# A two-layer graph block on eight cores: weights split head by head, one residual moved from TensorE to VectorE, and new orders

**Profile.** How to read it: one execution, slowest core, us unless ns; L and a number is a source line. 1 busy time by engine, 2 the same in 40 slices (tenths; PEclk the granted TensorE clock), 3 DMA queues, 4 the chain that set the end, 5 groups by cost and what they waited for, 6 DMA issues and landing times.

```text
span 143.7 us, 3293 instructions; the slowest of 8 cores (142.8 to 143.7 us)
## 1 busy us (share of the span) xinstructions
PE 136.5 (95%) x1016; PEld 128.7 (90%) x1016; DVE 120.7 (84%) x405; ACT 112.1 (78%) x268; POOL 55.8 (39%) x56
## 2 busy tenths in 40 slices
PE   6999799999999999999999999999999999999970
PEld 2478589999999999999999999999999999978950
DVE  2448899999989998998998499899976979666983
ACT  4574799699998999999999995999969883068210
POOL 2333999708269303497602224300361070320121
PEclk9999999999999999999999999999999999999996
DMA  5889984000000000000000000000200000000122
GB/s 98 189 231 276 286 245 108 2 0 0 5 0 2 0 5 0 2 0 0 5 2 2 0 5 0 0 2 5 68 7 0 5 0 0 0 5 28 45 73 73
DMA packets 6722, 6.37 MB, mean 44 GB/s; under 512 B 817, under 2 KB 6578, under 8 KB 6706
## 3 DMA queue, kind: packets, MB, share of 16 engines
q1 hardware_dynamic: 6706, 6.17, 16.0%
HBM read 5.12 MB, written 1.05 MB: 43 GB/s over the span
## 4 chain that ended last, share of the span: by engine, by line
PE 83%; DMA 6%; SPq 4%; issue 1%; ACT 1%; DVE 1%; POOLq 1%; POOL 0%; ACTq 0%
PE bank L477 47%; PE bank L658 16%; PE bank L495 9%; DMA z_all<-in_L_gnn_W_heads_dram 6%; PE bank L486 6%; PE bank L603 3%; SPq L247 1%; PE bank L687 1%; SPq L261 1%; PE bank L613 1%; PE bank L702 1%; SPq L255 1%; POOLq L34 1%; ACT h_f L966 0%; ACT wv_hi L944 0%
## 5 line engine op out<-in xcount | busy, mean ns | idle before, releaser
L1034 ACT ACTIVATE p_all<-z_all,negm 128x256 f32<-128x256 f32 x40 | 19.9, 504 | 0.2 <-DVE negm L1502 0.2
L1023 ACT ACTIVATE z_all<-z_all,f 128x256 f32<-128x256 f32 x40 | 17.8, 507 | 0.4 <-DVE m L1492 0.4
L1492 DVE CUSTOM_DVE_ANT_0 z_all<-bank,mask 128x256 f32<-128x256 f32 x40 | 14.5, 419 | 3.0 <-PE bank L603 1.7
L397 POOL TENSOR_TENSOR p_all<-p_all,rinv 128x512 f32<-128x512 f32 x8 | 8.7, 1097 | 18.4 <-DVE rinv L1524 18.3
L1327 DVE TENSOR_TENSOR pt_lo<-bank,pt_hi 128x512 fp32r<-128x512 f32 x17 | 11.6, 686 | 2.4 <-ACT pt_hi L1050 2.4
L477 PE MATMUL bank<-pt_hi,wh_hi 128*128 128x256 f32 x64 | 13.6, 292 | 0.0
L658 PE MATMUL bank<-wo_hi,ht_hi 128*128 128x258 f32 x64 | 13.2, 288 | 0.0
L658 PE MATMUL bank<-wo_lo,ht_hi 128*128 128x258 f32 x64 | 12.9, 283 | 0.0
L1050 ACT ACTIVATE pt_hi<-bank 128x512 fp32r<-128x512 f32 x17 | 9.9, 595 | 3.8 <-PE bank L495 3.8
L477 PE MATMUL bank<-pt_hi,wh_lo 128*128 128x256 f32 x64 | 12.7, 279 | 0.0
L1552 DVE SCALAR_TENSOR_TENSOR hh_all<-p_all,bank 128x512 f32<-128x512 f32 x16 | 10.8, 680 | 1.5 <-ACT p_all L1071 1.3
(11 more groups left out here) (186 smaller groups left out, 412.4 us busy)
## 6 DMA issues: line engine op xcount, KB each, us to landing
z_all<-in_L_gnn_W_heads_dram SPq DMA_DIRECT2D x4, 256.0 KB, 8.5
hh_all<-in_L_gnn_W_out_dram SPq DMA_DIRECT2D x1, 1024.0 KB, 9.5
x_all<-in_x_dram SPq DMA_DIRECT2D x3, 256.0 KB, 6.9
out_dram<-x_all SPq DMA_DIRECT2D x3, 256.0 KB, 2.8
wij<-in_L_gnn_W_t_dram SPq DMA_DIRECT2D x2, 256.0 KB, 4.8
w_f<-in_L_gnn_w_dram SPq DMA_DIRECT2D x2, 256.0 KB, 6.3
x_all<-in_x_dram SPq DMA_DIRECT2D x2, 128.0 KB, 2.2
p_all<-in_adj_t_dram SPq DMA_DIRECT2D x2, 128.0 KB, 3.6
```

The costliest lines, as they stand in the source:

```text
L397: nc.gpsimd.tensor_tensor(p[h], p[h], rinv[h][:, b].broadcast_to([P, NT, N]), ALU.mult).then_inc(pn_ready[h], 1)
L1023: nc.scalar.activation(z[h][:, i, :], z[h][:, i, :], ACT.Prelu, bias=f1, alpha=SLOPE).then_inc(leaky_ready[h], 1)
L1034: last = nc.scalar.activation(p[h][:, i, :], z[h][:, i, :], ACT.Exp, bias=m, accum_out=rsum[h][:, b, i, :])
L1492: last = nc.vector.tensor_tensor_reduce(z[h][:, i, :], tiles(BANK_ROWS[k][b])[:, h % 2, :], mask[:, i, :], 1.0, -3e38, ALU.add, ALU.max, m ...
```

**Timings so far.**

| | before |
|---|---|
| time, median of 3 | 145.91 us |
| the profiled execution: its own time | 145.88 us |
| the profiled execution: span of the slowest core | 143.7 us |
| spans of the eight cores | 142.8 to 143.7 us |
| mean granted TensorE clock, by core | 0.991 to 1.000 |
| TensorE busy | 136.5 us (95%), 1016 matmuls |
| VectorE busy | 120.7 us (84%) |
| ScalarE busy | 112.1 us (78%) |
| GpSimd busy | 55.8 us (39%) |

**Computes.**

```python
h = relu(layernorm(x))                         # x: 32 batches x 256 nodes x 256
x = x + deg * (h @ Wi.T + b) + adj @ (h @ Wj.T)
h = relu(layernorm(x))
# four attention heads, W_heads[h] 256x256, then one more with W_out 1024x256
Wh = h @ W
e  = leaky(f1 + f2.T); e = where(adj > 0, e, -1e9)
out = elu(softmax(e) @ Wh)                     # per head; concatenated; repeated with W_out
y = relu(out @ w1 + b1) @ w2 + b2 + out        # the feed-forward part and its residual
x = x + layernorm(y) * gamma + beta
```

**Patch.** The weights of the heads and of the output layer are split in four pieces, one for each head, where there were two pieces of two heads; one counting semaphore takes the place of a list. The residual of unit 2 (batch 2) in the feed-forward stage is added by VectorE (`ffn_residual(2)`, a sum into `y`, which the statistics then read) where TensorE had added it with a product by the identity (`add_residual(2)`); units 3 and 4 keep the product. The conversion of adjacency tile 1 goes from ScalarE to VectorE, and `adjacency_high` from VectorE to ScalarE; some further small calls move between the two and GpSimd. The order of calls, the heads' order, the waits of TensorE's list and the PSUM banks are new on all engines. The DMA list is as it was.

```diff
-        WO_CHUNKS, WV_CHUNKS = 2, 2
+        WO_CHUNKS, WV_CHUNKS = H, H
-        wv_lo, wo_lo = [sem(f"wv_lo_done{j}") for j in range(WV_CHUNKS)], [sem(f"wo_lo_done{j}") for j in range(WO_CHUNKS)]
+        wv_lo, wo_lo = sem("wv_lo_done"), sem("wo_lo_done")
-        SUMMED_FIRST = 2
+        SUMMED_FIRST = 3
...
@@ features (TensorE)
-                for j in sorted({h * WV_CHUNKS // H for h in heads_of_chunk(c)}):
-                    pe.wait_ge(wv_lo[j], 1)
+                pe.wait_ge(wv_lo, heads_of_chunk(c)[-1] + 1)
...
@@ TensorE's list, beginning
             gathered(0)
-            pe.wait_ge(degrees, 2)
             turn_h1(0)
+            spread_bias()
             spread_a(0)
-            spread_bias()
             own_products(0)
             neighbour_products(0)
+            gathered(1)
+            turn_h1(1)
+            pe.wait_ge(x1_ready, 1)
             spread_a(1)
-            pe.wait_ge(deg_b_ready, 2)
-            gathered(1)
-            pe.wait_ge(x1_ready, 1)
-            turn_h1(1)
+            pe.wait_ge(degrees, 2)
             spread_a(2)
             own_products(1)
+            pe.wait_ge(columns1_ready, 1)
+            spread_a(3)
             neighbour_products(1)
+            pe.wait_ge(columns1_ready, 2)
+            gathered(2)
+            pe.wait_ge(columns1_ready, 3)
             turn_h2(0)
...
@@ TensorE's list, end
             turn_out(2)
+            pe.wait_ge(ex_ready[4], 3)
             rows_of(2, 3)
+            add_bias(4)
+            add_bias(3)
             pe.wait_ge(hh_ready[3], 4)
-            add_residual(2)
+            ffn_hidden(2)
...
             ffn_output(2)
+            add_residual(3)
             ffn_hidden(3)
+            pe.wait_ge(y_ready, 3)
             ffn_hidden(4)
-            add_residual(3)
             ffn_output(3)
             add_residual(4)
             ffn_output(4)
...
@@ ScalarE's list, beginning
             own_scaled(1)
             wv_high(0)
+            h1t_high(1)
+            aht_high(1)
+            wv_high(1)
+            wij_high(1)
             affine_1(2, 0)
-            h1t_high(1)
             affine_1(2, 1)
-            aht_high(1)
+            wv_high(2)
             h1_high(2)
-            wv_high(1)
...
@@ VectorE's list, end
             elu_clip(4)
             elu_last(4)
+            ffn_residual(2)
             statistics_3(2)
             times_gamma(2)
             output(2)
             statistics_3(3)
+            statistics_3(4)
             times_gamma(3)
-            statistics_3(4)
+            times_gamma(4)
             output(3)
-            times_gamma(4)
             output(4)
```

More of the change, by code:

```diff
@@ L123, in gnn_block_kernel @@
         BANK_BIAS = 3
[L124 to L137, removed]
+        BANK_SPREAD = [4, 5, 0, 4]
+        BANK_H1T = [2, 7, 4, 7]
+        BANK_AH = [1, 6, 5, 6]
+        BANK_X1 = [5, 1, 4, 5]
+        BANK_H2T = [0, 5, 6, 3]
+        BANK_L2 = [0, 4, 6, 6]
+        BANK_OT = [0, 5, 5, 0, 0]
+        BANK_FF = [3, 0, 1, 7, 6]
+        BANK_Y = [4, 0, 6, 2, 3]
+        BANK_WH = [[0, 2, 6, 0], [2, 0, 0, 2], [6, 4, 6, 0]]
+        BANK_ROWS = [[6, 4, 2, 2], [7, 7, 5, 6], [5, 1, 0, 4]]
+        BANK_PT = [[7, 4, 2, 1, 0], [6, 3, 2, 4, 0], [5, 3, 6, 2, 0], [6, 3, 7, 3, 0], [3, 7, 3, 0, 4]]
+        BANK_PV = [[7, 4, 7, 5, 0], [4, 2, 3, 4, 0], [5, 2, 2, 0, 0], [6, 5, 6, 1, 0], [2, 5, 4, 5, 4]]
+        HEAD_ORDER = [[3, 1, 2, 0], [3, 1, 2, 0], [1, 2, 3, 0], [1, 0, 3, 2]]
         def tiles(k):
@@ L422, in _ @@
             rstd_1(3)
+            wv_low(0)
             rstd_2(0)
-            wv_low(0)
-            h1_low(2)
             wv_low(1)
             wij_low(1)
+            h1_low(2)
+            wv_low(2)
+            rstd_1(4)
+            wv_low(3)
+            rstd_2(1)
+            h1_low(3)
             x_plus_bias(2)
[L429 to L432, removed]
             x_plus_bias(3)
@@ L435, in _ @@
             wo_low(0)
-            normalise(3, 0)
             wo_low(1)
+            wo_low(2)
+            normalise(0, 0)
+            wo_low(3)
             rstd_2(2)
+            w1_low()
+            x1_plus_beta(0)
             rstd_2(3)
             normalise(1, 1)
+            normalise(2, 1)
             normalise(3, 1)
-            normalise(2, 1)
+            pt_low(2, 1)
             x1_plus_beta(1)
-            w1_low()
-            pt_low(2, 1)
+            normalise(0, 2)
+            w2_low()
             x1_plus_beta(2)
-            w2_low()
-            normalise(0, 2)
             ht_low(2, 1)
-            normalise(2, 2)
             out_plus_b2(0)
@@ L761, in _ @@
             neighbour_products(3)
+            pe.wait_ge(x1_ready, 3)
+            rows_of(0, 1)
             rows_of(1, 1)
-            rows_of(0, 1)
+            turn_p(1, 0)
             pe.wait_ge(wh_lo[0], 1)
-            turn_p(1, 0)
+            features(1, 1)
             pe.wait_ge(x1_ready, 4)
-            features(1, 1)
+            turn_p(2, 0)
             pe.wait_ge(z_ready[0], 2)
-            turn_p(2, 0)
             head_out(1, 0)
@@ L776, in _ @@
             pe.wait_ge(pt_lo[3], 1)
+            head_out(3, 0)
+            pe.wait_ge(pt_lo[0], 1)
             head_out(0, 0)
-            head_out(3, 0)
-            pe.wait_ge(hh_ready[1], 1)
+            pe.wait_ge(hh_ready[2], 1)
+            features(2, 1)
+            pe.wait_ge(hh_ready[3], 1)
             turn_h2(2)
             pe.wait_ge(wh_lo[1], 2)
-            features(2, 1)
-            pe.wait_ge(hh_ready[3], 1)
+            layer2(3, 0)
             layer2(1, 0)
-            layer2(3, 0)
-            pe.wait_ge(wh_lo[2], 2)
+            pe.wait_ge(h2t_lo, 3)
             features(0, 2)
             layer2(2, 0)
+            pe.wait_ge(wh_lo[0], 2)
+            rows_of(0, 2)
             turn_p(1, 1)
-            pe.wait_ge(hh_ready[0], 1)
-            rows_of(0, 2)
-            pe.wait_ge(wh_lo[0], 2)
+            layer2(0, 0)
+            pe.wait_ge(wh_lo[2], 2)
+            turn_p(0, 1)
             rows_of(1, 2)
-            layer2(0, 0)
-            turn_p(0, 1)
             pe.wait_ge(z_ready[0], 3)
@@ L798, in _ @@
             turn_p(2, 1)
+            pe.wait_ge(pt_lo[0], 2)
+            head_out(0, 1)
             pe.wait_ge(z_ready[1], 3)
-            head_out(0, 1)
             rows_of(2, 0)
+            pe.wait_ge(pt_hi[2], 2)
+            turn_p(3, 1)
             pe.wait_ge(hh_ready[1], 2)
-            turn_p(3, 1)
             head_out(2, 1)
@@ L874, in _ @@
             pe.wait_ge(f_full, 2)
+            ffn_output(1)
+            pe.wait_ge(w2h_lo, 3)
+            layer2(1, 3)
+            pe.wait_ge(y_ready, 2)
             head_out(2, 3)
-            pe.wait_ge(w2h_lo, 3)
-            ffn_output(1)
+            pe.wait_ge(hh_ready[1], 4)
             head_out(4, 2)
-            pe.wait_ge(hh_ready[0], 4)
             layer2(0, 3)
@@ L1127, in hidden_high @@
                 nc.scalar.activation(ff_s[0][:, :, n], ff[:, :, n], ACT.Copy).then_inc(f_hi, 1)
+            affine_1(0, 0)
             adjacency_full(0)
-            affine_1(0, 0)
-            adjacency_full(1)
             affine_1(0, 1)
             setup_degrees()
+            adjacency_high()
+            aht_high(0)
+            h1t_high(0)
             wij_high(0)
-            h1t_high(0)
-            aht_high(0)
             setup_bias()
@@ L1141, in _ @@
             wv_high(0)
+            h1t_high(1)
+            aht_high(1)
+            wv_high(1)
+            wij_high(1)
             affine_1(2, 0)
-            h1t_high(1)
             affine_1(2, 1)
-            aht_high(1)
+            wv_high(2)
             h1_high(2)
-            wv_high(1)
+            own_scaled(2)
             affine_2(0, 1)
             affine_2(0, 0)
-            own_scaled(2)
+            wv_high(3)
             h2t_high(0)
-            wij_high(1)
+            aht_high(2)
+            h1t_high(2)
+            w1_high()
             wo_high(0)
             wo_high(1)
-            aht_high(2)
-            h1t_high(2)
+            wo_high(2)
+            affine_1(3, 0)
+            wo_high(3)
             features_high(2, 0)
-            features_high(1, 0)
[L1159 to L1166, removed]
+            affine_2(1, 0)
+            affine_1(3, 1)
+            affine_2(1, 1)
+            features_high(0, 0)
+            h1_high_x(3)
+            own_scaled(3)
+            features_high(1, 0)
+            leaky(0, 0)
+            h2t_high(1)
+            leaky(2, 0)
+            h1t_high(3)
+            leaky(3, 0)
             leaky(1, 0)
-            h2t_high(1)
-            leaky(0, 0)
-            leaky(3, 0)
             aht_high(3)
-            h1t_high(3)
-            leaky(2, 0)
             probs(1, 0)
@@ L1179, in _ @@
             normalise(2, 0)
-            w2_high()
+            normalise(3, 0)
             pt_high(2, 0)
-            normalise(0, 0)
             elu_exp(1, 0)
             pt_high(3, 0)
+            leaky(3, 1)
```

(180 more changed lines are left out.)

44 lines of the change are left out of this document (13 added, 31 removed).

**Predicted.** TensorE, without a gap from 18.17 to 137.85 us, was taken to bound the kernel: 145.9 - 1.9 (earlier start 1.0, dropped product 0.87) + 0.3 (end) + 0.2 (middle) = 144.5 us, range 143.7 to 145.8 us.

**Outcome.** Run time went up by 0.57%.

| | before | after |
|---|---|---|
| time, median of 7 runs each | 145.71 us (145.55 to 146.0) | 146.56 us (146.09 to 146.88) |
| ratio, 95% interval | 1 | 1.0057 (1.004 to 1.0073) |
| the profiled execution: time, span of the slowest core | 145.88, 143.7 us | 146.88, 145.1 us |
| spans of the eight cores | 142.8 to 143.7 us | 143.3 to 145.1 us |
| TensorE busy, slowest core | 136.5 us, 1016 matmuls | 138.1 us, 1012 matmuls |

The kernel became slower by 0.85 us, or 0.6%. The totals don't say why: TensorE counts as more busy, with four fewer matmuls.

A forecast was written before the change was run, and what follows sets the result against it.

The forecast's parts named there:

- the start: Ahead of batch 1's own products on TensorE: an earlier copy of the turned h1 by ScalarE wins 1.0 us.
- the middle: From 30 to 40 us, VectorE and ScalarE, nearly full, are at times not ready for an earlier TensorE: 0.2 us charged.
- the product: Batch 2's residual product, dropped from TensorE's stretch without gaps: 0.87 us won.
- the end: VectorE's 0.69 us residual sum ahead of the last two units' statistics: 0.3 us charged, slack taking up part.
- the 1.18 us wait: TensorE's last sizeable gap before 18.17 us: batch 1's own products wait for ScalarE's copy of the turned h1.
- the dense stretch: TensorE from 18.17 to 137.85 us, where the chain of waits stays without a gap; 0.87 us of work to leave it.
- slack between the last two statistics: On VectorE, between unit 3's statistics at 137.85 us and unit 4's at 139.16 us: takes up part of 0.69 us.
- The rival: ScalarE and VectorE set the pace from 30 to 40 us; early start lost, TensorE gaps: near 147 us; slower 0.12.

**Why the prediction was wrong.**

The main cause of the slower time is the new order of the calls at the beginning, with two new waits between about 17 and 54 us. In the mean of the cores of one execution, the stretch from the own products of batch 1 (those of its h1 with Wi) to the first product with W_out took 36.65 us in place of 35.60. A run took each wait away:

- The turn (transpose) of batch 0's h2 was put behind the gathering product with the adjacency, right ahead of the features product that needs its copy. TensorE waited there on all eight cores, 0.42 us by the row and 0.67 us counted from the start of the call ahead of it; up to the own products of batch 2 every core lost 0.74 us. With the turn put early again, 0.42 us of it came back, and 0.23 us was lost again behind it.
- ScalarE's split of w1 was put ahead of the splits of the output weights, and it waits for the last of six small loads. Six of eight cores were idle there for 0.40 to 1.31 us, and the stretch up to the first product with W_out grew by 0.31 us in the mean and by 0.66 us on the slowest core. With w1's load counted on a semaphore of its own, all of that came back.

With a semaphore of its own for w1's load, and nothing else changed, the kernel took 146.22 us (ratio 1.002 to the kernel before, interval 1.0007 to 1.0034, against 1.0057, interval 1.004 to 1.0073); with the turn of h2 put early besides, 146.0 us (ratio 1.0007, interval 0.9996 to 1.0018). So in the time the two edits take back most of the loss, and what is left isn't clear of zero. The spans of the cores show that this isn't the whole account: their mean over all executions was 143.2 to 143.3 us before, 144.3 us after, and 143.8 us with both edits, so half of the longer span is still there. The time doesn't show it because the part of an execution that lies outside the span of its slowest core is 1.8 us in every changed kernel and 2.15 us in the kernel before; no run shows why.

Step by step. In the spans, I had the start at -1.0 us, the middle at +0.2, the product at -0.87 and the end at +0.3; measured were -0.12, +1.26, -0.55 and +0.56 (0.40 up to the end of VectorE's list, 0.16 behind it).

- **"From 18.17 us on TensorE has no gap, so the early start counts": right of the kernel before, wrong as a forecast.** The absence of gaps is a property of an order, and the order was replaced. I priced the new order in the middle at 0.2 us; from the own products of batch 1 to the end of the last product with W_out it cost 1.26 us (1.05 and 0.21). This is the step that failed, and it could be seen in the diff: the turn of h2 moved next to its reader, and the split of w1 moved ahead of work that the path needs, with a wait for loads issued last.
- **"1.0 us of the 1.18 us wait is won": wrong too, and nearly as dear.** It measured 0.12 us in the mean, and 0.03 to 0.40 us in the five other kernels with this beginning. The 1.18 us was read on core 4, the slowest of the profiled execution; the other seven waited there for 0.40 to 0.68 us. Core 4 itself did start 1.14 us sooner (17.03 against 18.17 us), but then other cores were the slowest. From the own products of batch 0 to those of batch 1 the wait is gone, and the mean went from 7.35 to 6.97 us; but the own products of batch 0 started at 10.63 us and not at 10.36. ScalarE now converts the first adjacency tile behind an affine that waits for x, and on core 7 TensorE was idle for 1.09 us ahead of the turn of the adjacency. Other kernels with this beginning have 10.29 to 10.65 us there, so this second number varies by more than it lost.
- **"The residual product takes 0.87 us out of the dense stretch": wrong as a reason.** In the old order the product ran while the softmax of the last batch kept TensorE from going on: with the product alone taken out and the sum put in on VectorE, TensorE reached the next turn 0.24 us sooner, VectorE's list ended 0.64 us later behind its input, and the kernel took 146.14 us where the kernel before took 145.80 (ratio 1.0025). A matmul that fills a wait reads as busy like any other. In the new order the stretch from the end of the products with W_out to the output product of unit 2 did become 0.55 us shorter. The bias product of unit 4 now runs behind the turn of the last rows, where the residual product had been, and no longer between the two turns of the probabilities p: the first turn of p comes 0.17 us sooner, and from there to the output product it is 3.03 us in place of 3.41.
- **"VectorE's sum costs 0.3 us at the end, as slack between the last two statistics takes up the rest": near in size by luck.** From the output product of unit 2 to the end of VectorE's list it was 0.40 us more. The slack wasn't there: in the kernel before VectorE waited for TensorE for only 0.07 us of the 1.31 us between the starts of these statistics, and with the old order kept the sum cost 0.64 us (8.39 to 9.03 us). In the new order the sum held the last statistics up by 0.04 us, and the new order itself cost the rest: TensorE's last output product starts 0.21 us later, and VectorE needs 0.15 us more behind its last statistics.
- **The rival**, which had ScalarE and VectorE set the pace and several new gaps on TensorE for 147 us, had the right kind of loss, new gaps on TensorE of 0.3 to 0.5 us and an early gain that is mostly not there, and its time was nearer to 146.56 than my 144.5. I gave it 12 in 100. Its size for the gaps was 1.5 us beyond what I charged; the middle cost 1.06 us beyond it.

What stays open: 0.56 us between the own products of batch 1 and the first product with W_out (0.33 us up to the own products of batch 2, 0.23 us behind them), and 0.22 us from there to the end of the last one, that the kernel with both waits mended still has over the kernel before. Between 30 and 35 us, on core 3, VectorE and ScalarE are full in the kernel with w1's load on its own semaphore (5.00 and 4.99 of 5 us), but they are as full in the kernel before (5.00 and 4.98), and no run isolated it.

**What to carry to other kernels.**

A busy engine without gaps tells about one order only; when a change moves calls, look at each moved call for what it now waits for, and at what stood between a producer and its reader. Work taken from the bottleneck engine is won only if nothing else would have held the engine there: find the wait that the work was hiding, by the time from the last thing that it released to the next thing that it needs. And read a wait on all cores before pricing it, since the slowest core of one execution is slowest partly because that wait was long on it.

**What the runs showed of the hardware that was not expected.**

- The landing of the same last load differs by core inside one execution: the split that waits for it started at 25.43 to 27.10 us on the six cores that were idle ahead of it, and it was there before 24.73 us on core 4. Here that wait was worth 0.40 to 1.31 us by core, and the time of an execution is that of its slowest core.
- Apart from such waits the cores agree closely: with w1's load counted on a semaphore of its own, the stretch from the first features product to the first product with W_out took 29.36 to 29.42 us on all eight, and in the kernel before 29.75 to 29.78 us. In no kernel but the one after the change did the cores of the profiled execution differ by more than 0.12 us there, whereas the times of executions spread by 0.8 us in the kernel after. So a difference of 0.2 us in a stretch can be read there.
- A wait of TensorE can cost more than the idle time in its row: 0.42 us idle ahead of the features product, and 0.67 us from the start of the turn ahead of it, by the 1.02 us that it took and the 0.35 us of a turn that is followed at once.
- The part of an execution's time that lies outside the span of its slowest core is steady for a kernel, and not the same for all: 2.10 to 2.20 us in the executions of the kernel before, 1.77 to 1.88 us in those of the others, also in the one that differs from it by the residual alone.
